# Table stores, the degree store and the first loads of three passes in a four-layer graph network

### Which function is being tuned?

```python
deg = jnp.maximum(segment_sum(ones, dst, 3125), 1.0)
h = relu(layernorm(x)); x = x + L0(h)     # three graph convolutions, weights dis[src] * dis[dst], dis = deg ** -0.5
h = relu(layernorm(x)); x = x + L1(h)     # sums of [h[src], |h[dst] - h[src]|] over the edges of a node
h = relu(layernorm(x)); x = x + L2(h)     # sums of relu([h[row], h[col]] @ w_m1 + b_m1) @ w_m2 + b_m2, then an update
h = relu(layernorm(x)); x = x + L3(h)     # relu(sum((h[src] + rel_emb[type]) @ W) * norm + h @ loop)
```

### Which lines change?

In the fast branch the tables are no longer stored: SP adds their counts to the semaphores at once. The degrees are transposed by PE to 25 rows of 128, copied out of PSUM by ACT, and stored as rows after the ring loads of gcn2. The first loads of gcn0 follow the edge stage directly; those of the distance pass wait for the last dense product of gcn2 instead of the end of the phase; those of the message pass are issued when the distance pass has used its last buffer. On DVE the first two slot matrices of each pass are made before the wait for the phase ahead, the last count of the edge stage comes after the degrees' first step, and the reciprocal of the counts after scale. The load of the degrees into acc now follows all loads of the message pass.

```diff
@@ SP @@
+            def no_tables(n):
+                sp.sem_inc(store, 16 * CH * n)
+                sp.sem_inc(stored, CH * n)
+
             with sp.If(unfitting == 0):
                 edge_loads()
+                no_tables(1)
             with sp.Else():
                 sp.wait_ge(ea_in_s[0], 16 * ZG)
-
-            sp.wait_ge(deg_c, 1)
-            sp.dma_start(deg_d.rearrange("b p -> p b"), deg[:, :], allow_slow_non_contiguous=True).then_inc(deg_out, 16)
-            store_table("scale", tab_rows["a"], o, "dve", "hd")
+                store_table("scale", tab_rows["a"], o, "dve", "hd")
...
-            phase_done(sp, "gcn2")
+            sp.wait_ge(deg_row, 1)
+            sp.dma_start(deg_d, deg_rows[:, :]).then_inc(deg_out, 16)
 
             with sp.If(unfitting == 0):
+                sp.wait_ge(row_done, row_at("gcn2", CH - 1, CH - 1))
                 load_bucket_rows("sage")
+                no_tables(2)
+                sp.wait_ge(b_oht["sage"], UNITS)
+                load_bucket_rows("mlp")
             with sp.Else():
-                sp.sem_inc(passed, 1)
-
-            with sp.Fori(0, CH) as c:
+                with sp.Fori(0, CH) as c:
+                    ... the two stores of the sage tables
             phase_done(sp, "sage")
             sp.wait_ge(deg_out, 16)
             sp.dma_start(acc[0:1, 1, :], deg_d.rearrange("(a b) p -> a (b p)", a=1)).then_inc(deg_back, 16)
 
             with sp.If(unfitting == 0):
-                load_bucket_rows("mlp")
-            with sp.Else():
-                sp.sem_inc(passed, 1)
-            store_table("mlp", tab_rows["a"], m_bb, "act", "m.out")
-            with sp.If(unfitting == 0):
+                no_tables(1)
                 phase_done(sp, "mlp")
                 ring_rows("rel")
             with sp.Else():
-                sp.sem_inc(passed, 1)
+                store_table("mlp", tab_rows["a"], m_bb, "act", "m.out")
@@ DVE @@
             def fast_edges():
...
-                count_out(NB - 1, 0)
-                dve.wait_ge(a_cnt, after(NB - 1))
                 dve.wait_ge(e_deg, after(NB - 1))
...
             link(dve.tensor_scalar(small[:, 0, :], deg[:, :], 1.0, None, ALU.max))
             dve.sem_inc(deg_c, 1)
+            with dve.If(unfitting == 0):
+                count_out(NB - 1, 0)
+                dve.wait_ge(a_cnt, after(NB - 1))
...
-            link(dve.tensor_scalar(small[:, 5, :], cnt[:, :], 1.0, None, ALU.max))
-            link(dve.reciprocal(rcnt[:, :], small[:, 5, :]))
...
             over_chunks(dve, "dve", "scale", lambda c: rest_2("scale", c, g_p, SPLIT, res), scaled_start)
+            link(dve.tensor_scalar(small[:, 5, :], cnt[:, :], 1.0, None, ALU.max))
+            link(dve.reciprocal(rcnt[:, :], small[:, 5, :]))
...
             def distance_pass():
+                slot_ones_T("sage", 0)
+                slot_ones_T("sage", 1)
+                phase_done(dve, "gcn2")
                 negative(0)
                 negative(1)
-                slot_ones_T("sage", 0)
-                slot_ones_T("sage", 1)
...
             def message_pass():
                 slot_ones_T("mlp", 0)
                 slot_ones_T("mlp", 1)
+                phase_done(dve, "sage")
...
@@ ACT @@
             act.activation(small[:, 1, :], small[:, 0, :], ACT.Sqrt).then_inc(root_c, 1)
+
+            act.wait_ge(deg_turn, 1)
+            act.activation(deg_rows[:, :], ps[0:NB, 2048:2176], ACT.Copy).then_inc(deg_row, 1)
@@ PE @@
+            pe.wait_ge(deg_c, 1)
+            pe.transpose(ps[0:NB, 2048:2176], deg[:, :], ident[:, :]).then_inc(deg_turn, 1)
```

More of the change, by code:

```diff
@@ L106, in build @@
         small = sb("small", [128, 6, NB])
+        deg_rows = sb("deg_rows", [NB, 128])
         stats = {t: sb("stats_" + t, [128, CB, 6]) for t in ("n", "m")}
@@ L205, in build @@
         pe_n, act_n, dve_n, pool_n = sem("pe_n"), sem("act_n"), sem("dve_n"), sem("pool_n")
-        deg_out, deg_back, acc1_in = sem("deg_out"), sem("deg_back"), sems("acc1_in", CH)
+        deg_turn, deg_row, deg_out, deg_back, acc1_in = sem("deg_turn"), sem("deg_row"), sem("deg_out"), sem("deg_back"), sems("acc1_in", CH)
         s_ohs, s_pre, s_mul, s_rank, s_ohr, s_val, s_slot, s_col, s_row, s_rowc, rows_out, s_keep = (sem(n) for n in (
@@ L576, in _ @@
                     ring_rows(p)
-                    sp.sem_inc(store, 16 * CH)
-                    sp.sem_inc(stored, CH)
+                    no_tables(1)
                 with sp.Else():
@@ L584, in _ @@
                         store_table(p, tab_rows["a"], tb, "dve", "hn")
-            phase_done(sp, "gcn2")
+            sp.wait_ge(deg_row, 1)
+            sp.dma_start(deg_d, deg_rows[:, :]).then_inc(deg_out, 16)
             with sp.If(unfitting == 0):
+                sp.wait_ge(row_done, row_at("gcn2", CH - 1, CH - 1))
                 load_bucket_rows("sage")
+                no_tables(2)
+                sp.wait_ge(b_oht["sage"], UNITS)
+                load_bucket_rows("mlp")
             with sp.Else():
-                sp.sem_inc(passed, 1)
-            with sp.Fori(0, CH) as c:
[L593 to L597, removed]
+                with sp.Fori(0, CH) as c:
+                    for k, (e, name, dst, src) in enumerate((("act", "tp", "a", tb), ("dve", "tq", "b", m_bb))):
+                        sp.wait_ge(step_sem[e], at(e, "sage", c, name))
+                        sp.dma_start(tab_rows[dst][:, blk(c), :], src[:, :, :]).then_inc(store, 16)
+                        sp.wait_ge(store, (stored_at("sage", c, k) - 1) * 16)
+                        sp.sem_inc(stored, 1)
             phase_done(sp, "sage")
@@ L1007, in _ @@
             dve.sem_inc(deg_c, 1)
+            with dve.If(unfitting == 0):
+                count_out(NB - 1, 0)
+                dve.wait_ge(a_cnt, after(NB - 1))
+            with dve.Else():
+                dve.sem_inc(passed, 1)
             dve.wait_ge(root_c, 1)
@@ L1170, in _ @@
             with dve.If(unfitting == 0):
-                phase_done(dve, "gcn2")
                 distance_pass()
@@ L1210, in _ @@
             with dve.If(unfitting == 0):
-                phase_done(dve, "sage")
                 message_pass()
```

### What did one profiled run look like?

One profiled execution on the slowest core, in us unless ns is written; L12 is line 12 of the kernel. 1 busy time (PEld: TensorE's weight loads), 2 busy tenths in 40 slices (PEclk: granted clock), 3 DMA queues, 4 the chain that ended last, 5 costly groups with the idle time before them and its releaser, 6 DMA issues. The chain is left out here.

```text
span 2428.3 us, 46543 instructions
## 1 busy us (share of the span) xinstructions
PE 1991.9 (82%) x16909; PEld 1382.5 (57%) x16988; DVE 1548.1 (64%) x3313; ACT 874.8 (36%) x1466; POOL 423.2 (17%) x326
## 2 busy tenths in 40 slices
PE   1768999999929999995988888857999986466797
PEld 1444555555515555664777777656898873233354
DVE  3996766676742434365777777556888865699701
ACT  2004555555520211234666666453323224211000
POOL 0441111111101211122555555410000000000000
PEclk6888999999969999997999999978999997699999
DMA  4001111111147655542333333113444420100063
GB/s 132 3 0 40 65 59 59 58 58 58 65 63 221 201 182 186 180 128 58 97 97 97 96 97 95 52 33 102 131 130 128 127 91 16 67 0 0 14 187 112
DMA packets 157799, 217.43 MB, mean 90 GB/s; under 512 B 14499, under 2 KB 110478, under 8 KB 157234
## 3 DMA queue, kind: packets, MB, share of 16 engines
q1 hardware_dynamic: 157619, 214.97, 29.1%
HBM read 179.49 MB, written 35.44 MB: 89 GB/s over the span
## 5 line engine op out<-in xcount | busy, mean ns | idle before, releaser
L1888 PE MATMUL ps<-area 128*128 128x128 bf16 x7500 | 475.8, 220 | 17.4 <-DVE area L1107 17.3
L1888 PEld LDWEIGHTS ps<-area 128*128 128x128 bf16 x7500 | 426.7, 98 | 60.0 <-issue 51.7
L1816 PE MATMUL ps<-area 128*128 128x128 bf16 (+1 forms) x2934 | 409.0, 299 | 58.6 <-DMA area<-a_d 48.3
L1484 ACT ACTIVATE msg<-ps 128x512 fp32r<-128x512 f32 x471 | 277.8, 596 | 289.0 <-PE ps L1888 275.8
L1816 PEld LDWEIGHTS ps<-area 128*128 128x128 bf16 x3000 | 232.6, 98 | 232.3 <-issue 59.1
L1917 PE MATMUL ps<-msg,ohseg 128*128 128x512 f32 (+1 forms) x1250 | 294.9, 357 | 69.3 <-POOL msg L715 44.1
L1118 DVE SCALAR_TENSOR_TENSOR msg<-ps,msg 128x512 fp32r<-128x512 f32 x314 | 214.9, 684 | 181.2 <-ACT msg L1484 181.1
L1735 PE MATMUL ps<-area 128*128 128x385 f32 x900 | 326.7, 503 | 0.0
L715 POOL TENSOR_TENSOR msg<-area,msg 128x512 fp32r<-128x512 f32 (+1 forms) x157 | 228.6, 1456 | 228.9 <-ACT area L1490 227.4
L957 DVE TENSOR_TENSOR area<-iota_b,slotc 128x640 bf16<-128x640 bf16 x250 | 190.6, 819 | 116.3 <-PE ps L1744 116.2
L1735 PEld LDWEIGHTS ps<-area 128*128 128x128 f32 x900 | 161.4, 190 | 156.4 <-issue 63.7
(11 more groups left out here) (182 smaller groups left out, 1876.6 us busy)
## 6 DMA issues: line engine op xcount, KB each, us to landing
area<-a_d SPq DMA_DIRECT2D x100, 800.0 KB, 4.5
area<-rows_sage SPq DMA_DIRECT2D x156, 256.0 KB, 3.3
area<-rows_mlp SPq DMA_DIRECT2D x156, 256.0 KB, 3.3
a_d<-area SPq DMA_DIRECT2D x25, 800.0 KB, 3.5
e_d<-area SPq DMA_DIRECT2D x25, 192.0 KB, 3.4
tab_a<-area SPq DMA_DIRECT2D x15, 320.0 KB, 2.4
acc<-e_d SPq DMA_DIRECT2D x15, 320.0 KB, 4.9
area<-ea_in SPq DMA_DIRECT2D x50, 42.5 KB
```

The lines of the kernel that those rows point to most:

```text
L1484: act.activation(msg[u % 3][:, 0:n, k, :], z_bank(u, n).rearrange("p (q f) -> p q f", f=D), func)\
L1816: last = pe.matmul(ps[:, at_ps + k:at_ps + k + width], parts[:, q * CB + s, part, :], ring[r][:, s, k:k + width], start=(q == 0 and s == 0 ...
L1888: last = pe.matmul(z_bank(u)[:, 128 * j:128 * j + 128], ohT[u % 3][:, j, side_of, :], parts(b, s)[:, part, :], start=(opens and part == 0 ...
```

### How fast was the old version?

| | |
|---|---|
| time, median of 3 runs | 2435.55 us (2435.29 to 2437.02) |
| the profiled execution's own time | 2430.07 us |
| its span in the profile | 2428.3 us |
| PE busy | 1991.9 us (82%) |
| DVE busy | 1548.1 us (64%) |
| ACT busy | 874.8 us (36%) |
| granted clock of PE, mean | 0.93 |
| 683 to 733 us: PE busy, granted clock | 1.62 of 50 us, 0.53 |
| 733 to 740 us: PE busy, granted clock | 7.00 of 7 us, 0.73 |
| 740 to 750 us: PE busy, granted clock | 9.89 of 10 us, 1.00 |
| DMA packets under 512 B | 14499 of 157799 |

### What did the forecast say?

The prediction took the kernel, where the change acts, to be bound by hand-overs, not by an engine. Its terms, 17.4 + 1.7 + 1.6 = 20.7 us, took 2435.6 to 2415 us, with a range of 2409 to 2420.

### What happened to the run time?

The kernel now needs 0.96% less time.

The change made the kernel faster: 2410.52 us median of 4 runs (2409.59 to 2412.18) against 2435.42 us for the kernel before (2435.15 to 2437.02), 24.9 us less; the ratio is 0.9904 with a 95% interval of 0.9891 to 0.9916.

What follows compares the result with a forecast made beforehand.

Steps and rivals of the forecast that it cites:

- The gain at gcn0: Start of gcn0: without DVE's 12.73 us wait and the late ring loads, PE starts at about 714.5 us, 17.4 us earlier.
- PE's slow first microseconds: Start of gcn0: PE's clock is low after either idle time, so these stay and only move.
- the outcome feared: gcn0's first chunk and later hand-overs at low clock, degrees' load delaying mlp: over 25 us lost, 2441 us; chance of slower 0.02.
- The distance pass: Start of the distance pass: first slot matrix made at about 1125.6 instead of 1127.28 us, saving 1.7 us.
- The message pass: Start of the message pass: of DVE's 3.87 us wait for its load, 1.6 us go.
- the entry into the branch: Start of the message pass: about 2.3 us of its 3.87 us wait were to stay.
- Hidden, as forecast: PE's transpose and ACT's copy fall into idle time; the degrees' load, behind the message pass's last load, should be hidden.
- The sum of 20.7 us: Whole kernel: 17.4 + 1.7 + 1.6 us saved, so 2435.6 becomes 2415 us.

### Why was the prediction right, and where a step of it was off?

The main cause of the 24.9 us is the start of the dense products of gcn0. Before, SP issued the first load of the adjacency matrix at 726.66 us, behind the store of the degrees (3200 single numbers) and five table stores. The degrees' store took 17.6 us to land, the first table store behind it 16.0 us, and DVE waited 12.73 us for that one to be counted before its second chunk of scale; PE stood idle for 48.27 us and began at 731.93 us. After, the load goes out at 691.14 us and PE begins at 714.31 us, when scale is done; of its idle time 29.06 us stay. With only the five table stores of scale left out, PE began at 714.60 us and the kernel took 2417.26 us against 2434.89 us for the kernel before on the same chip; with only the degrees' store turned and moved, PE began at 719.47 us and the kernel took 2422.86 us; with both put back into the new kernel, PE began at 732.33 us and it took 2429.93 us.

- The gain at gcn0, forecast at 17.4 us, was 17.6 us against the first trace of before and 17.8 us against a second trace of the same kernel. The forecast laid DVE's wait of 12.73 us and the late ring load one behind the other, and both are there: the degrees' store alone accounts for 12.7 us (732.13 to 719.47 us), the ring loads behind the last table store for the 5.2 us up to 714.31 us. The wait of DVE came from the degrees' store, since the same table stores without it made DVE wait for nothing. The Trainium skill, "DMA: Bandwidth & Descriptors", section "Queues, rings and completion order", says that each DMA engine takes the descriptors of one ring in their order. The traces agree: SP's first table store, issued at 692.01 us, released DVE at 708.33 us when it stood behind the degrees and took 16.0 us to land; with the degrees' store turned and moved it took 2.4 us, and DVE went on at 696.00 us with no idle time.
- That PE's slow first microseconds would stay and only move was right, and the outcome feared, a low clock through much of the first chunk, did not come: the first chunk of gcn0 took 26.77 us before and 26.49 us after. The windows of after show a granted clock of 0.58 over the first 5 us, after 29.06 us of idleness, and 1.00 over the next 10 us (the last row is the first 20 us of mlp, which bears on the last section):

```profile
714.00:719.00 5.00, 4.69 (x21) 2.37 (x22) 0.65 (x3) 0.00 (x0) 2.79 (x2) 0.58 0.00 0
...
719.00:729.00 10.00, 10.00 (x77) 5.63 (x75) 0.00 (x0) 0.00 (x0) 0.00 (x0) 1.00 0.62 198
...
1975.80:1995.80 20.00, 18.87 (x36) 8.78 (x36) 3.26 (x12) 2.14 (x3) 0.00 (x0) 0.53 0.00 0
```

- The distance pass, forecast at 1.7 us (its first slot matrix no longer waits for its load), gave 1.63 us between the end of gcn2 and the end of sage, against either trace of before. At the hand-over itself less is seen: PE's first product of the pass came 3.20 us after the end of gcn2 against 4.62 us in the first trace of before and 4.11 us in the second, 1.4 and 0.9 us less. So the closeness of 1.63 to 1.7 is in part luck. With DVE's old order put back and the loads left early it was 3.38 us: the early load is the main part.
- The message pass is the step that was off in size. It was forecast at 1.6 us: DVE had waited 3.87 us for its load, and 2.3 us of that were expected to stay as the entry into the branch, as at the distance pass. PE's first product of the pass came 0.86 us after the end of sage instead of 4.51 us in the first and 4.73 us in the second trace of before, so 3.65 and 3.87 us were gained: of the 2.3 us nothing stayed. DVE went from the last step of sage to its first slot matrix in 0.23 us, and with its old order put back in 0.42 us. The 2.3 us had been read from the distance pass, where they are real in every trace (2.08 to 2.57 us, marked "issue") and stay in after; that they hold for the other pass was assumed. Why one entry costs them and the other doesn't, no run shows.
- Hidden, as forecast: PE's transpose and ACT's copy of the degrees fall into PE's idle time ahead of gcn0, and the degrees' late load holds nobody up, as PE's first product of mlp follows ACT after 0.41 us of idle time in before and after alike.
- Left out of the sum, and small: DVE's last count of the edge stage now comes behind the degrees' first step. From PE's last adjacency product to DVE's first step of scale it is 691.00 - 682.37 = 8.63 us before and 691.03 - 683.25 = 7.78 us after, 0.85 us less. The edge stage of that execution happened to end 0.88 us later, so the start of scale did not move against that trace, and the 17.6 us hide part of the gain at gcn0: counted from PE's last adjacency product, PE's start came after 31.06 us instead of 49.56 us, 18.5 us less. With the table stores alone left out, and this count where it was, PE began gcn0 31.93 us after its last adjacency product, so the moved count is worth about 0.87 us of that, and only where nothing else holds the start.
- The sum of 20.7 us gave 2415 us; 2410.5 us were measured, within the range of 2409 to 2420. Of the 4.2 us that were gained beyond the sum, 2.1 to 2.3 are the message pass and 0.2 to 0.4 are gcn0. The rest, about 1.7 us, is spread over stages that the change doesn't touch, and lies within the uncertainty of the ratio (3 us).

### What carries over to other kernels?

Where one queue serves several consumers, read for each wait what stands ahead of its transfer in the queue: here a store of 12.8 KB took 17.6 us, and it cost 12.7 us where a store that DVE waited for stood behind it. It cost nothing where only the ring load stood behind it, though that landed 21.0 us after its issue, because it was there 1.6 us before PE could use it. Either take the slow transfer out, or take away the wait behind it; doing both moved PE's start by only 0.3 us against doing the second. A cost measured at one hand-over ("issue", 2.3 us of entry) did not hold at the next one of the same form, and has to be read at each. Where a trace and the median of its kernel differ by several microseconds, take the trace a second time before laying stages side by side.

### What did the runs show of the hardware that was not expected?

One kernel's traces differ in how soon PE's clock rises behind a hand-over, and that alone moved stages by some microseconds: the stage mlp took 106.54 us in the first trace of before, with a granted clock of 0.74 in its first 20 us, and 109.46 us in the second, with 0.51. All seven traces fall to one side or the other by that clock: 106.1 to 106.5 us with 0.73 or 0.74 (the first of before, the part at scale put back, DVE's order put back) and 108.8 to 109.5 us with 0.51 to 0.53 (the second of before, the new kernel, the degrees alone turned, the tables of scale alone left out). The Trainium skill, "TensorE: Matmul & The Clock Gate", section "What's actually happening", says that the gate runs on its own time and does not start anew with the kernel, so that the point of the rise varies from run to run; the two traces of one kernel agree, with 2.9 us between them in this stage, though none shows the gate's own timing.

The store of the degrees, 3200 numbers of 4 bytes, took 17.6 us from its issue to its landing in the first trace of before (17.8 us in the second), against 2.4 us for the 320 KB of a table store with nothing slow ahead of it. It passed its length on to whatever stood next in the queue: the first table store took 16.0 us behind it, and with that one left out the first ring load of 800 KB took 21.0 us, against 5.1 us in the new kernel.
